# Four row biases of a two-layer graph network: one matmul of three bf16 parts in place of a single-precision matmul

### What does this kernel compute?

```python
edge_index = jnp.stack([src, dst])
xn = _layernorm(x, axis=-1)
x = x + _L0_gnn_ref(edge_index, edge_type_8, 3125, xn, ...) + _L0_mix_ref(xn[None], w_qkv, w_out, b_out)[0]
x = x + _L0_ffn_ref(_layernorm(x, axis=-1)[None], ...)[0]
...
# in _L0_mix_ref:  return jnp.einsum('bne,de->bnd', out, w_out) + b_out      <- bias 1
# in _L0_ffn_ref:  y = jnp.einsum('bkh,hd->bkd', h, w2) + b2                 <- bias 2
# in _L1_gnn_ref:  tri_out = jax.nn.relu(agg @ W.T + b)                      <- bias 3
# in _L1_mix_ref:  return jnp.einsum('bnf,cf->bnc', out, Wout) + bout        <- bias 4
```

### What does the change do?

Each bias row is loaded three times, into partitions 0, 32 and 64 of a tile that is zeroed at the start of the program. Once per block VectorE turns it into three bf16 parts that add up to the single-precision value (a rounded copy, the rounded remainder, and the remainder of that). The bias matmul then has 65 partitions of bf16 ones and bf16 parts, in which all rows but the three are zero.

```diff
-        rowb = sb("rowb", [1, 2, DIM])
+        rowb = sb("rowb", [65, 2, DIM])
+        bias3 = sb("bias3", [65, 2, DIM], BF16)
+        ones3 = sb("ones3", [65, 128], BF16)
...
+        def split_biases(e, ch):
+
+            ch(e.tensor_copy(bias3[:, :, :], rowb[:, :, :]))
+            for rows in ((32, 64), (64,)):
+                for p in rows:
+                    ch.add(e.tensor_tensor(rowb[p:p + 1], rowb[p:p + 1], bias3[p:p + 1], ALU.subtract))
+                ch.wait()
+                for p in rows:
+                    ch.add(e.tensor_copy(bias3[p:p + 1], rowb[p:p + 1]))
+                ch.wait()
+
+        SPLIT_OPS = 7
...
+                e.memset(rowb[:, :, :], 0.0).then_inc(s_const, 1)
+                e.memset(ones3[:, :], 1.0).then_inc(s_const, 1)
...
-                e.dma_start(rowb[0:1, 0, :], A["L0_mix_b_out"]).then_inc(s_cw_in, 16)
-                e.dma_start(rowb[0:1, 1, :], A["L0_ffn_b2"]).then_inc(s_cw_in, 16)
+                e.dma_start(rowb[0:65:32, 0, :], A["L0_mix_b_out"].broadcast_to([3, DIM])).then_inc(s_cw_in, 16)
+                e.dma_start(rowb[0:65:32, 1, :], A["L0_ffn_b2"].broadcast_to([3, DIM])).then_inc(s_cw_in, 16)
...
-            e.matmul(ps, ones[0:1, 0:ROWS], bias, start=False, stop=True).then_inc(done, 1)
+            e.matmul(ps, ones3[:, 0:ROWS], bias, start=False, stop=True).then_inc(done, 1)
...
-                    e.matmul(bank[5][0:ROWS, 0:DIM], ones[0:1, 0:ROWS], rowb[0:1, 1, :], start=False, stop=True)\
+                    e.matmul(bank[5][0:ROWS, 0:DIM], ones3[:, 0:ROWS], bias3[:, 1, :], start=False, stop=True)\
                         .then_inc(s_y, 1)
...
-                for s in (s_mixed_read, s_x2T, s_yread):
+                for s in (s_x2T, s_yread):
                     e.sem_inc(s, 1)
...
                 build_onehots(e, g2, 0, Chain(e, s_vec, vec[0]))
+                split_biases(e, Chain(e, s_vec, vec[0] + 1))
+                e.sem_inc(s_mixed_read, 1)
+                vec[0] += SPLIT_OPS
...
                 def gnn_rows(t):
                     e.wait_ge(s_aggT, t + 1)
+                    if t == 0:
+                        e.wait_ge(s_ewkvc, 2)
...
-                    e.matmul(ps, ones[0:1, 0:ROWS], rowb[0:1, 1, :], start=False, stop=True).then_inc(s_gnn, 1)
+                    e.matmul(ps, ones3[:, 0:ROWS], bias3[:, 1, :], start=False, stop=True).then_inc(s_gnn, 1)
...
-                        e.matmul(ps, ones[0:1, 0:ROWS], rowb[0:1, 0, :], start=False, stop=True).then_inc(s_fmix, 1)
+                        e.matmul(ps, ones3[:, 0:ROWS], bias3[:, 0, :], start=False, stop=True).then_inc(s_fmix, 1)
...
                 center_heads(e, ch, wkv1, hsm_sum[:, :])
                 e.sem_inc(s_ewkvc, 1)
+                split_biases(e, ch)
+                e.sem_inc(s_ewkvc, 1)
```

More of the change, by code:

```diff
@@ L922, in _ @@
                 e.wait_ge(s_wkvc, 1)
-                e.wait_ge(s_const, 20)
+                e.wait_ge(s_const, 22)
                 def keys_and_values(t):
@@ L1098, in edges_and_mix @@
                     e.wait_ge(s_cxts, t + 1)
-                    mix_rows(e, xts[0], rowb[0:1, 0, :], bank[1][0:ROWS, 0:DIM], s_mixed, s_mixed_read, t)
+                    mix_rows(e, xts[0], bias3[:, 0, :], bank[1][0:ROWS, 0:DIM], s_mixed, s_mixed_read, t)
                 def ffn(t):
@@ L1217, in _ @@
                 e.dma_start(b1e[:, :], A["b1e"]).then_inc(s_dw_in, 16)
-                e.dma_start(rowb[0:1, 0, :], A["L1_mix_bout"]).then_inc(s_dw_in, 16)
-                e.dma_start(rowb[0:1, 1, :], A["L1_gnn_b"]).then_inc(s_dw_in, 16)
+                e.dma_start(rowb[0:65:32, 0, :], A["L1_mix_bout"].broadcast_to([3, DIM])).then_inc(s_dw_in, 16)
+                e.dma_start(rowb[0:65:32, 1, :], A["L1_gnn_b"].broadcast_to([3, DIM])).then_inc(s_dw_in, 16)
                 e.dma_start(row_idx[:, :], src_rec).then_inc(s_dw_in, 16)
```

### Where does the old version spend its time?

One profiled execution on the slowest core, in us unless ns is written; L12 is line 12 of the kernel. 1 busy time (PEld: TensorE's weight loads), 2 busy tenths in 40 slices (PEclk: granted clock), 3 DMA queues, 4 the chain that ended last, 5 costly groups with the idle time before them and its releaser, 6 DMA issues. The chain is left out here.

```text
span 2416.2 us, 37133 instructions
## 1 busy us (share of the span) xinstructions
PE 2000.4 (83%) x8882; PEld 1450.2 (60%) x8883; DVE 1014.4 (42%) x2943; ACT 404.2 (17%) x885; POOL 1369.8 (57%) x1442
## 2 busy tenths in 40 slices
PE   2899679899998948989898972599897998969991
PEld 0444357676676736767676751366565666658991
DVE  6322344455544514434344437355553444431224
ACT  0211111111111101222122210111110000013330
POOL 0000177777777647777777730777776557514551
PEclk7899889999999979999999995799998778869996
DMA  9757444444444433333333332433333323412226
GB/s 228 185 158 228 133 117 152 151 152 151 137 151 145 140 122 102 103 101 102 104 100 102 99 101 69 136 103 101 101 103 98 99 81 104 138 42 67 70 67 186
DMA packets 124545, 291.88 MB, mean 121 GB/s; under 512 B 27929, under 2 KB 66123, under 8 KB 117568
## 3 DMA queue, kind: packets, MB, share of 16 engines
q0 software_dynamic: 65376, 178.61, 25.4%
q1 hardware_dynamic: 43762, 70.02, 10.1%
q10 hardware_dynamic: 15320, 42.27, 5.6%
HBM read 218.24 MB, written 72.55 MB: 120 GB/s over the span
## 5 line engine op out<-in xcount | busy, mean ns | idle before, releaser
L319 POOL DMA_INDIRECT whole<-rel_table,row_idx x832 | 820.4, 986 | 302.3 <-issue 246.7
L393 PE MATMUL bank<-whole 128*125 x2700 | 662.6, 404 | 114.6 <-SPq L327 96.5
L393 PEld LDWEIGHTS bank<-whole 128*125 128x125 f32 x2700 | 526.5, 199 | 237.1 <-issue 147.2
L319 POOL DMA_INDIRECT whole<-row_table,row_idx x416 | 413.6, 994 | 168.7 <-issue 124.3
L345 DVE TENSOR_TENSOR whole<-iota_t,dst_of 128x750 f32<-128x750 f32 x225 | 199.8, 938 | 80.2 <-PE bank L393 51.9
L685 PE MATMUL bank<-whole,xts 128*125 128x512 f32 x400 | 178.4, 599 | 5.5 <-POOL xts L562 5.4
L953 PE MATMUL bank<-split 128*125 128x512 f32 (+1 forms) x750 | 170.0, 383 | 1.0 <-DVE split L999 1.0
L953 PEld LDWEIGHTS bank<-split 128*125 128x125 f32 x750 | 132.7, 186 | 39.7 <-issue 11.6
L1506 POOL DMA_INDIRECT side<-row,aux x58 | 56.1, 967 | 155.6 <-PE bank L1706 96.9
L562 POOL COPY xts<-xnt 128x250 f32 x25 | 9.7, 395 | 230.7 <-PE bank L685 157.5
L685 PEld LDWEIGHTS bank<-whole,xts 128*125 128x125 f32 x400 | 75.5, 190 | 94.8 <-issue 88.1
(11 more groups left out here) (323 smaller groups left out, 2306.2 us busy)
## 6 DMA issues: line engine op xcount, KB each, us to landing
rel_table<-hst SPq DMA_DIRECT2D x25, 896.0 KB
rel_table<-hst ACTq DMA_DIRECT2D x25, 896.0 KB
whole<-in_L_gnn_bases SPq DMA_DIRECT2D x64, 240.0 KB, 8.6
whole<-rel_table,row_idx POOLq DMA_INDIRECT x832, 2.8
whole<-in_L_ffn_W SPq DMA_DIRECT2D x16, 512.0 KB, 8.3
whole<-row_table,row_idx POOLq DMA_INDIRECT x416, 2.8
whole<-done ACTq DMA_DIRECT2D x5, 1120.0 KB
rel_w<-whole SPq DMA_DIRECT2D x64, 64.0 KB, 2.8
```

The source lines that it names most:

```text
L319: e.indirect_dma_start(ring[:, c % SLOTS, 0:DIM], None, g.table, bass.IndirectOffsetOnAxis(ap=row_idx[:, c:c + 1].bitcast(U32), axis=0))\
L393: mm = e.matmul(ps[0:ROWS, 0:g.width], hots[h][:, j, :], ring[:, ds(slot, 1), 0:g.width].rearrange("p a d -> p (a d)"), start=False, stop= ...
```

### How long did it take before?

| what | value |
|---|---|
| time, median of 3 | 2420.91 us (2420.12 to 2421.3) |
| profiled execution | 2417.95 us, span 2416.2 us |
| mean granted TensorE clock | 0.908 of full speed |
| busy: TensorE, weight loads | 2000.4 us (83%), 1450.2 us (60%) |
| busy: VectorE, ScalarE, GpSimd | 1014.4 us (42%), 404.2 us (17%), 1369.8 us (57%) |

### What did the forecast say?

Gathers were to set the pace in layer 0's stage, TensorE in some stretches of layer 1's. 4 + 8 - 1 = 11 us off 2420.9 gave 2410 us, 8 times in 10 between 2399 and 2420.

### Did it help?

Change in run time: -1.0%.

The changed kernel takes 2394.2 us (median of 4 runs, 2389.08 to 2397.45) against 2421.11 us before: a ratio of 0.9896, 95% interval 0.9881 to 0.9911. It is 27 us faster, about 1.1%.

The account below looks back on a forecast made before the run.

Parts of the forecast that it names:

- the likeliest place: Layer 1's gather stage: TensorE sets the pace in some stretches, likeliest the attention groups; GpSimd waited 38.7 us in 500 us.
- the share of the saved TensorE time that reaches the end: Layer 1's gather stage: about a third of the 25 us of TensorE time saved there shortens the kernel, 8 us.
- the other gather stage: Layer 0's gather stage, at the gathers' pace: half of 5.8 us of waits plus some 2 us in its tail, 4 us.
- charge of 1 us for the split: Seven small VectorE operations per gather stage, while the first rows are still being gathered; charged 1 us.
- The price of a bias: Bias matmuls of both stages, by record times: about 0.39 us saved per gnn bias, 0.62 us per attention bias.
- 0.62 us for an attention bias: Layer 1's attention biases: single-precision pair of 0.94 us against 0.32 us half-width, saving 0.62 us on each of 25.
- landing wait: TensorE waiting for gathered rows, 31.4 us in 500 us of layer 1's stage; savings just ahead of one are lost.
- the other side: Start of layer 1's stage: split delays one-hots, ring stalls, idler TensorE clocks lower; about 2427 us; slower by over 0.2%: 0.08.

### Why was the prediction wrong: right side, less than half the size?

**The main cause.** The gain lies in the attention groups of the last gather stage (layer 1), which the prediction had named as the likeliest place. TensorE held up the row gathers there for 38.7 us in 500 us, and the change took that to 10.3 us; the stage's gathers took 543.6 us in place of 575.6, and what follows the last one 5 us less. With the biases of layer 1 alone changed the kernel took 2392.3 us, with those of layer 0 alone 2430.6 us, slower than before. The step that failed is the share of the saved TensorE time that reaches the end: the prediction put it at a third in this stage, 8 us, and the trace shows 37 us, more than the 30 us that all the work saved there is worth at full clock. Its 4 us from the other gather stage came out as a loss of 8 us, and its charge of 1 us for the split does not show. So the traced sum is 37 - 8 = 29 us where 8 + 4 - 1 = 11 us were forecast.

**The price of a bias.** The prediction took busy time per record, 0.71 us for a single-precision pair against 0.32 us for a half-width matmul, and so 0.39 us per bias at full clock. The step left out what stands between the records: from the matmul ahead of a bias to the one behind it were 0.932 us and are 0.329 us, a saving of 0.60 us. It mattered little to the sum: for the 50 biases of layer 1 it makes 30 us at full clock in place of the 25 us that the prediction had. That its 0.62 us for an attention bias came so near was luck, as it was read from rows partly at half clock. A matmul of a single row neither lets its own weights load behind a 128-row matmul nor lets the next weights load behind it; the loader's idle 0.33 us before and behind it said so. With the single-precision biases spread over 65 rows, zeros but for the first, a bias took 651 ns; with one bf16 row it took 558 ns. So rows and width are worth about 0.28 and 0.32 us in one order, 0.23 and 0.37 us in the other. The Trainium skill, "TensorEngine Tiling (Array Packing)", section Tiling Modes, says under Key Properties that a change of tiling mode drains TensorE, and lists modes for 32 and 64 rows; the trace agrees in so far as one row costs these waits and 65 rows do not, though it does not show the mode.

**The share that lands.** The prediction let a third of the TensorE time saved in that stage reach the end, 8 us, as savings ahead of a landing wait are lost. In fact about 30 of the 32 us come from one stretch of a hundred gathers, in which GpSimd waited 36.8 us for TensorE before and 5.7 us after; TensorE waited 0.3 us there for rows to land before, so a landing wait had hardly anything to take. And more came back than the saved work: 168 us at a granted clock of 0.79 became 138 us at 0.89, by estimate 10 us of full-clock time and 20 us of half-clock time. Before, two of the first three attention groups ran at 1.2 GHz, 15.7 and 15.5 us in place of 8.5; the clock fell at their beginning, with TensorE at work, and stayed down until they were over. The prediction did not ask what would become of that half-clock time. Of the eight kernels traced, only the three with single-row single-precision attention biases had any of the stage's first three groups wholly at half clock (two, two and one of them). What holds the clock up stays open. The length of a group alone does not decide it: with one bf16 row a group takes 6.4 us at full clock, and its second and third spent 6.0 and 6.5 us at half clock, while with 65 single-precision rows it takes 6.7 us, and none of the three lost any.

**Half of the saving was enough.** About half of the saving per bias gave the same time: 2394.7 us with 65 single-precision rows (651 ns), 2393.2 us with one bf16 row (558 ns), 2394.2 us with the whole change (329 ns). In the stage of layer 1 the smaller savings did gain less, 28 and 23 us against 32 us, but they lost only 2 and 3 us in the other gather stage, where the whole change lost 8 us. Changing the attention bias alone gave 24.5 us in the stage's gathers and the graph bias alone 17.5 us, but both 33 us. After the change little is left to win there: the 416 gathers at 1.25 us are 520 us, the stretched ones add some 19 us, and GpSimd's waits for TensorE in all of the stage come to 10.6 us.

**The other gather stage.** That it runs at the pace of the gathers was right: TensorE's wait for rows doubled from 16.3 to 33.6 us in 400 us. That some 4 us would still land was wrong in sign. The gathers took 1001 ns each in place of 981, 8 us over 416 of them: in the new order two gathers per tile begin during the build of the one-hots in 17 of the 25 tiles, where it was 8, and in one such tile they took 1.62 and 1.40 us in place of 0.95. A long gather ended 0.81 to 0.83 us after a comparison of the build; one that began ahead of the build was not held. No run took the builds away, so this cause is read from the traces alone. With this stage alone changed the kernel was 0.6% slower. The Trainium skill, "SBUF — State Buffer", section Who interferes with whom, has VectorE operations with two SBUF inputs contend with GpSimd instructions that read SBUF; the one-hot build compares two SBUF tiles and the gather takes its row numbers from SBUF, and the trace agrees with that for the gathers that begin during a comparison: after the change 42 of them took 1.39 to 1.66 us in place of 0.95.

**The split and the other side.** The split of layer 1 took about 4 us of VectorE and not 1, but no cost of it shows: after a hundred gathers the stage stood at 128.3 us, where it was 129.9. The way to a slower kernel, a late one-hot build and an idler TensorE at a lower clock, did not come: the mean granted clock rose from 0.908 to 0.916.

### What carries over to other kernels?

Price a small matmul by the time from its neighbour ahead to its neighbour behind, not by its record: a one-row bf16 matmul between full ones cost 0.56 us where its record says 0.32, and with zeros on 65 partitions it cost 0.33. Where TensorE is just slower than the stream that feeds it, look at the granted clock of that stretch before guessing what share of a saving lands: here the stretch gave back more than the work removed, because half-clock time went with it, and past the feeder's pace little more could come. Where the feeder already sets the pace, a faster TensorE here only moved the other engines against each other, and that cost 8 us.

### What was not expected of the hardware?

- A bias of one bf16 row (558 ns) took longer than one of 65 bf16 rows (329 ns), although 62 of the 65 hold only zeros.
- The granted clock fell and stayed at half for 20.5 us with TensorE at work all along: the fall came among matmuls of 8 to 40 columns, and in the stretch products of 128 rows alternated with pairs of one row.
- An indirect DMA's issue on GpSimd went from 0.95 to as much as 1.71 us when it began while VectorE compared two SBUF tiles, and ended a fixed 0.82 us after the end of a comparison; one already under way when the comparisons began kept its 0.95 us.
